# Row limit and its register taken out of 1,717 indirect gathers in a graph attention kernel

**Profiler page.** The page is one execution under the profiler, slowest core; times in us unless marked ns, Lnnn a source line. Parts: engine busy times, 40 slices in busy tenths (PEclk is TensorE's granted clock), DMA queues, the critical chain, the costliest instruction groups (busy, mean ns, idle before and its releaser), DMA issues.

```text
span 2723.1 us, 54490 instructions
## 1 busy us (share of the span) xinstructions
PE 2449.3 (90%) x13850; PEld 1684.9 (62%) x13850; DVE 2184.2 (80%) x4794; ACT 1173.1 (43%) x3662; POOL 1879.8 (69%) x1743
## 2 busy tenths in 40 slices
PE   1999899999999999999999999999999999999996
PEld 1444566666666666666666666666666666666664
DVE  5333688888888888888888888888888888888886
ACT  0111444444445444444444444444544444444443
POOL 0000777777777777777777777777777777777774
PEclk9999798999999989999999999998999998999998
DMA  1555777777777777777766667776777776677777
GB/s 61 179 198 188 208 208 201 204 207 207 202 204 202 204 209 202 205 199 205 206 200 199 196 198 206 206 203 190 203 206 205 205 201 194 196 208 205 199 179 144
DMA packets 228036, 534.05 MB, mean 196 GB/s; under 512 B 65718, under 2 KB 105398, under 8 KB 227990
## 3 DMA queue, kind: packets, MB, share of 16 engines
q0 software_dynamic: 137504, 451.03, 59.1%
q1 hardware_dynamic: 83462, 57.17, 7.4%
q10 hardware_dynamic: 7056, 25.69, 2.3%
HBM read 494.71 MB, written 40.63 MB: 197 GB/s over the span
## 4 chain that ended last, share of the span: by engine, by line
PE 61%; DVE 17%; issue 15%; ACT 4%; DVEq 1%; DMA 0%; ACTq 0%; POOL 0%; POOLq 0%
PE bank L675 28%; PE bank L644 10%; PE bank L555 6%; DVE prod L1181 5%; PE bank L626 4%; PE bank L690 3%; ACT qs L811 3%; PE bank L683 2%; PE bank L691 2%; DVE tu L1220 2%; DVE ys L1214 1%; PE bank L665 1%; PE bank L631 1%; PE bank L590 1%; DVE dexp L1235 1%
## 5 line engine op out<-in xcount | busy, mean ns | idle before, releaser
L494 POOL DMA_INDIRECT kv<-kv_rows,src_l x1717 | 1873.3, 1091 | 807.8 <-issue 760.0
L675 PE MATMUL bank<-kv,onehot 128*128 128x264 f32 x3366 | 872.1, 400 | 0.0
L1181 DVE TENSOR_TENSOR prod<-kv,bank 128x512 f32<-128x512 f32 x900 | 567.7, 649 | 271.9 <-PE bank L644 270.8
L644 PE MATMUL bank<-qs,onehotT 128*128 128x256 bf16 x5118 | 728.1, 283 | 3.2 <-DVE prod L1181 3.2
L675 PEld LDWEIGHTS bank<-kv,onehot 128*128 128x128 f32 x3366 | 615.7, 195 | 97.8
L644 PEld LDWEIGHTS bank<-qs,onehotT 128*128 128x128 bf16 x5118 | 510.4, 101 | 181.6 <-issue 50.9
L1188 DVE TENSOR_REDUCE score<-prod 128x32 f32<-128x1024 f32 (+1 forms) x500 | 530.6, 1061 | 17.2
L1272 DVE TENSOR_TENSOR kv<-kv 128x1024 f32<-128x1024 f32 (+1 forms) x495 | 506.6, 1056 | 0.0
L838 ACT ACTIVATE onehot<-bank 128x512 f32<-128x512 f32 (+1 forms) x495 | 241.0, 529 | 596.8 <-PE bank L609 534.9
L847 ACT ACTIVATE onehotT<-bank 128x512 bf16<-128x512 f32 (+1 forms) x505 | 258.7, 533 | 243.4 <-PE bank L626 242.4
L555 PE MATMUL bank<-wkv,kv 128*128 128x512 f32 x392 | 177.1, 595 | 0.0
(11 more groups left out here) (220 smaller groups left out, 2423.0 us busy)
## 6 DMA issues: line engine op xcount, KB each, us to landing
kv<-kv_rows,src_l POOLq DMA_INDIRECT x1717, 3.8
kv_rows<-kv ACTq DMA_DIRECT2D x49, 512.0 KB, 3.0
xw<-x SPq DMA_DIRECT2D x102, 128.0 KB
result<-yy SPq DMA_DIRECT2D x101, 128.0 KB
xr<-x SPq DMA_DIRECT2D x99, 128.0 KB, 3.5
kv<-x SPq DMA_DIRECT2D x49, 256.0 KB, 2.6
dst_l<-dst_pad SPq DMA_DIRECT2D x102, 9.5 KB
src_l<-src_pad SPq DMA_DIRECT2D x102, 8.5 KB
```

Of the source, the lines that this page charges most:

```text
L494: pool.indirect_dma_start(out=kv[:, c.slot, g, 0:2 * D], out_offset=None, in_=kv_dram, in_offset=bass.IndirectOffsetOnAxis(ap=src_l[:, c.s ...
L644: last = nc.tensor.matmul(ps_q[q % 3][:, (g - g0) * D:(g - g0 + 1) * D], onehotT[:, k.slot, g], qs[:, k.slot, part], start=(part == 0), st ...
L675: last = nc.tensor.matmul(ps_agg[:, 0:WC], onehot[:, g], kv[:, c.slot, g, D:D + WC], start=(g == 0), stop=(g == G - 1))
L1181: v.tensor_tensor(prod[:, q // 2 % 2, g0 % 4:g0 % 4 + gn], kv[:, k.slot, g0:g0 + gn, 0:D], ps_q[q % 3][:, 0:gn * D].rearrange("p (g d) -> ...
```

**Timings so far.**

| what | value |
|---|---|
| median of 3 runs | 2714.45 us (2711.31 to 2719.57) |
| the profiled execution's own time | 2725.06 us |
| its span | 2723.1 us |
| TensorE (PE) busy | 2449.3 us, 90% |
| DVE busy | 2184.2 us, 80% |
| ACT busy | 1173.1 us, 43% |
| POOL busy | 1879.8 us, 69% |
| DMA moved | 534.05 MB, mean 196 GB/s |

**Reference program.**

```python
k = (h @ Wk.T + bk).reshape(n, H, DK)          # n = 12500, H = 8, DK = 32
q = (h @ Wq.T + bq).reshape(n, H, DK)
v = (h @ Wv.T + bv).reshape(n, H, DK)
k = jnp.einsum('nhd,hde->nhe', k, rel_att)
v = jnp.einsum('nhd,hde->nhe', v, rel_msg)
score = jnp.einsum('ehd,ehd->eh', q[dst], k[src]) * rel_pri / sqrt_dk
m = jax.ops.segment_max(score, dst, num_segments=n)
ex = jnp.exp(score - m[dst])
z = jax.ops.segment_sum(ex, dst, num_segments=n)
attn = ex / z[dst]
agg = jax.ops.segment_sum(v[src] * attn[:, :, None], dst, num_segments=n)
t = agg.reshape(n, D_OUT)
trans = t @ Wa.T + ba
alpha = jax.nn.sigmoid(skip)
y = trans * alpha + h * (1.0 - alpha)
# result: layernorm(x + y)
```

**Modification.** The gathers of the main loop lose the arguments that compare each row number with the last row, N - 1, and the register that held this number is no longer loaded. The one gather of the setup (line 476), whose limit is a constant, keeps its arguments. The row numbers are the same, and all lie below N: they are `src`, padded behind the end with zeros.

```diff
@@ -481,7 +481,6 @@
             pool.wait_ge(kv_out[0], 16 * (PL + 2))
             pool.wait_ge(kv_out[1], 16 * (PL + 1))
             n = turns(pool)
-            last_row = pool.to_reg(N - 1)
 
             def gather(c):
 
@@ -493,8 +492,8 @@
                     for g in range(g0, g0 + gn):
                         pool.indirect_dma_start(
                             out=kv[:, c.slot, g, 0:2 * D], out_offset=None, in_=kv_dram,
-                            in_offset=bass.IndirectOffsetOnAxis(ap=src_l[:, c.slot, g:g + 1], axis=0),
-                            bounds_check=last_row, oob_is_err=False).then_inc(gat[c.slot][g // 2], 16)
+                            in_offset=bass.IndirectOffsetOnAxis(ap=src_l[:, c.slot, g:g + 1], axis=0))\
+                            .then_inc(gat[c.slot][g // 2], 16)
 
             gather(Chunk(0, 0))
             gather(Chunk(0, 1))
```

**Effect.** About level: a run takes 0.31% more time than it did.

| | kernel before | changed kernel |
|---|---|---|
| median of 20 runs each | 2717.27 us (2711.31 to 2726.64) | 2727.07 us (2719.66 to 2732.69) |
| profiled execution's own time | 2725.06 us | 2722.83 us |
| mean granted clock of that execution | 0.947 | 0.947 |
| POOL busy | 1879.8 us | 1731.8 us |

The ratio is 1.0031 with a 95% interval of 1.002 to 1.0041: by it the kernel is slower by 0.31%. The two medians lie 9.8 us apart and the two means 8.3 us. The two profiled executions don't show it. The one of before is among the long runs of its kernel, that of after among the short ones of its own, and both have the same granted clock.

What follows compares the result with a forecast made beforehand. The prediction took TensorE, busy 90% of the span, to set the main loop's pace, with POOL's gain going into waiting. The terms summed to about 0 us, plus or minus a few us of contention: 2713 us, range 2700 to 2724 us.

Steps and rivals of the forecast that it cites:

- What gathers cost and what POOL does with the gain: Main-loop gathers on POOL: each loses 50 ns; POOL gains 0.85 us a chunk, spent waiting for the freed buffer.
- A slower form of the gather: Main-loop gather on POOL: without a limit takes 100 ns longer, 1.2 us a chunk beyond slack, about 2800 us; held unlikely.
- The sum for the end is therefore about 0 us; earlier transfers shift some contention, which I put at a few us in either direction: End of the kernel: about 0 us, as the aggregation is not earlier; contention from earlier transfers, a few us either way.
- within 0.3%: Whole kernel: time changes by no more than 0.3% either way; chance 0.66.
- The centre: Whole kernel: the predicted time of 2713 us, within a range of 2700 to 2724 us.

**Why the prediction was wrong.**

**What gathers cost and what POOL does with the gain: right.** The forecast took 50 ns off a gather as its case and put the gain into POOL's wait for the freed buffer. The gather went from 998 to 946 ns, POOL's busy time in the loop from 1847 to 1702 us, and its wait for the aggregation from 47.5 to 191.2 us. The chain that ended last has POOL at 0% before and after.

**A slower form of the gather: did not happen.** The forecast named, as the strongest way to a slower kernel, a gather that takes 100 ns longer without its limit, for about 2800 us, and held it unlikely. The gather became shorter by 52 ns.

**"The sum for the end is therefore about 0 us; earlier transfers shift some contention, which I put at a few us in either direction": this step failed.** It counted microseconds of engine time only, and at a fixed clock that was nearly right. The term that it left out is TensorE's clock. The kernel took 2727.07 us against 2717.27 us, outside the range that ended at 2724 us, and the outcome held likeliest, within 0.3%, missed by a hair, at 0.31%. The main cause of the measured loss is a lower mean granted clock, that is more turns of the loop with a stretch at 1.2 GHz, and more time in them. On the first chip the changed kernel ran at 0.9454 and 2729.9 us, the kernel before at 0.9491 and 2718.3 us. Among the runs of one kernel, over all the kernels tried, time changed by 2.7 us for each 0.001 of clock, which makes 10.0 of those 11.6 us. The slow pairs of turns (two turns in a row of over 25 us, where most take 23.1 to 24.7) go roughly with the spans of the eleven profiled executions. The three with 9 pairs still lie 6 us apart, so the pairs are not all of it:

| profiled execution | slow pairs | its span, us |
|---|---|---|
| limit put back as a constant, first chip | 6 | 2711.5 |
| limit put back as a constant, third chip | 7 | 2719.1 |
| changed kernel, third chip | 8 | 2718.2 |
| changed kernel, the one of the first comparison | 9 | 2720.4 |
| kernel before | 9 | 2723.1 |
| changed kernel, 128x1 memset of POOL a gather | 9 | 2726.7 |
| changed kernel, three empty instructions a gather | 11 | 2724.5 |
| changed kernel, 128x74 memset of POOL a gather | 11 | 2727.4 |
| changed kernel, first chip | 11 | 2727.5 |
| changed kernel, one empty instruction a gather | 13 | 2736.5 |
| kernel before, memset of VectorE a turn | 16 | 2750.9 |

**The centre was low as well.** 2713 us was built on the median of three runs, 2714.45 us. Twenty runs of the same kernel have a median of 2717.27 us. That is 2.8 of the 14 us by which the centre missed.

**How so little comes to so much.** The loop is of a kind that alternates between a turn of 23.1 us at full clock and one of 24.7 us with a half-speed stretch, and sometimes falls into a slow pair of 25.7 and 25.3 us. What changes is how often. A single 59 ns memset of VectorE a turn, put into the kernel before, left each kind of turn as long as it was to 0.03 us, and raised the slow pairs from 9 to 16 in the profiled executions. With it 66 of the 98 turns have a stretch at half speed, without it 59. The kernel took 2746.84 us instead of 2726.76 us, though 99 x 0.059 us is only 5.8 us. The Trainium skill, page "TensorE: Matmul & The Clock Gate", section "Part 1: The HAM clock gate (the "warmup" mystery)", says that the unit which sets the clock looks at activity in windows that run freely and are not reset when a kernel starts. The trace agrees as far as it goes: turns with the same 133 matmuls are granted 1.00, 0.93 or 0.89, so it is not the work of a turn alone that decides, and the 107 changes of the clock in the execution of before lie on one evenly spaced grid of times, to 2 ns, whatever the turns take. Where the clock falls, it does so behind the two waits of TensorE for ScalarE's copies of q, the first of which begins some 18 us into a turn: all 50 falls in the 98 turns come 19.5 to 21.7 us into one. The same waits in the next turn mostly leave it at full speed.

In the changed kernel VectorE shifts by as little. In the median of the full-clock turns of 23.0 to 23.15 us (23 before, 24 after) VectorE's scan at line 1212 starts 12.37 us into the turn before and 12.39 us after, its reciprocal 17.59 and 17.62 us, and the turn is 23.06 and 23.08 us long. With the limit put back as a constant it is 23.06 us again, and the clock is back at 0.9488 with the time at 2719.28 us against 2717.09 us. So it is the limit that makes the difference on that chip, not the one register load ahead of the loop and not the place of the code. The constant comes with a 29 ns MOVE on POOL's sequencer ahead of each gather, so whether the 52 ns are the check itself or the reading of a register is not shown.

**What is not shown.** Why shorter gathers delay VectorE by 0.02 us a turn. With memsets that brought the gathers back to 1.29 us apart, 1.30 before, the changed kernel took 2733.94 us, against 2722.14 us for the kernel before. So nearly the old pace is not enough for the old clock. But that was on a chip where the changed kernel without them took 2722.25 us, so there was nothing to bring back, and whether pace or form is what counts where the change does cost time was not tested. Nor is it shown that the 0.02 us is what lowered the clock; the memset on VectorE, which delayed the scan by 0.01 us, shows only that a delay of that order can. And the size belongs to the chip: on another chip the same changed kernel took 2722.25 us against 2722.14 us (ratio 1.0009, 0.9996 to 1.0022), at clocks of 0.9476 and 0.9484, so there the forecast's time and its "within 0.3%" would have held. Yet the shift of VectorE was as large in the changed kernel's execution there, or larger: the scan at 12.40 us, the reciprocal at 17.63 and the turn 23.09 us long, against 12.37, 17.59 and 23.05 us with the constant limit on the same chip. The shift alone does not settle the time. The kernel before itself had medians of 2717.1, 2726.8 and 2722.1 us on three chips. The clocks of the 20 runs of before behind the first comparison are not known, but those of the changed kernel are, with a mean of 0.9460.

**What to carry to other kernels.**

Where the profile shows the clock at half speed in some turns of a loop and not in others, a change of hundredths of a microsecond in a turn can move the time by tenths of a per cent (here by 0 to 0.7%, never clearly to a shorter time): widen the range of a forecast by that, even where the sum of engine time is zero. Judge such a change at equal clock first, time against mean granted clock over many runs, and on more than one chip. An engine that gains time off the critical path gives none back, so here a shorter gather is worth nothing by itself.

**What the hardware showed that I had not expected.**

- A row limit on an indirect gather of 128 rows costs 52 ns (998 against 946 ns in the median). Given as a constant it costs the same, with a MOVE of 29 ns on POOL's sequencer ahead of each gather that does not show in the gathers' pace (1.30 us in both).
- POOL leaves 0.30 us between two gathers, and small work is free in it. A memset of 128x1 (118 ns) changed nothing, nor did one or three empty instructions, which leave no row in the trace: a gather came every 1.25 us in each. A memset of 128x74 (174 ns) moved it to 1.29 us.
- A 59 ns instruction on VectorE, which the profile has 80% busy, cost 20 us (0.70%) on the chip where it was tried.
- The same gap of TensorE is followed by a fall of the clock in one turn and not in the next. TensorE waits twice for ScalarE's copies of q (lines 590 and 683), some 18 us into a turn. In the kernel before it fell to half speed behind these waits in one turn, and in the next it stayed at full speed, with about as little busy time of TensorE (1.48 and 1.53 us of 3). Windows of 1 us (window, its us, TensorE's busy us first, granted clock third from the right):

```profile
1066.00:1067.00 1.00, 0.33 (x4) 0.05 (x1) 0.99 (x7) 0.62 (x3) 0.70 (x2) 1.00 0.95 308
1067.00:1068.00 1.00, 0.83 (x9) 0.54 (x9) 1.00 (x4) 0.30 (x2) 0.89 (x1) 1.00 0.80 237
1068.00:1069.00 1.00, 0.32 (x2) 0.32 (x3) 0.97 (x2) 1.00 (x4) 0.80 (x1) 0.87 0.70 193
1069.00:1070.00 1.00, 1.00 (x6) 0.70 (x5) 1.00 (x2) 0.69 (x3) 0.69 (x2) 0.50 0.68 229
```

```profile
1091.00:1092.00 1.00, 0.26 (x2) 0.14 (x3) 0.99 (x6) 0.68 (x3) 0.82 (x1) 1.00 0.90 268
1092.00:1093.00 1.00, 0.58 (x9) 0.40 (x8) 0.97 (x3) 0.61 (x2) 0.69 (x2) 1.00 0.63 225
1093.00:1094.00 1.00, 0.69 (x6) 0.64 (x7) 1.00 (x1) 1.00 (x4) 0.72 (x1) 1.00 0.72 168
1094.00:1095.00 1.00, 1.00 (x7) 0.63 (x6) 1.00 (x2) 0.21 (x1) 0.97 (x1) 1.00 0.73 188
```

What differs is when the waits come against the even grid of times on which the clock changes. In the first of the two turns a point of that grid comes 20.1 us into the turn, just behind the second wait; in the next one it comes 19.3 us in, as that wait begins. That is the likely reason why a delay of hundredths of a microsecond, summed over turns, moves the time. The number of falls does not change: there are 50 in the 98 turns of the kernel before and 50 with the memset on VectorE. What changes is how long the clock stays down, 291 us of the execution before and 342 us with the memset.
